# Coefficients stored as full rows once a half image, three coefficient buffers, and strips written out with constant waits, in a content-adaptive filter kernel

## The diff under test

The refined coefficients of a half image are gathered in one buffer of full rows (256 columns, not 130), and stored once both chunks are done: 64 stores of 512-byte rows where there were 128 with rows of 252 or 260 bytes. The buffer of norms shrinks to one row, with the other three taken from `coef`. Three coefficient buffers replace four; SyncE issues the load for strip s + 3 when the spreads of strip s are done, before it was when those of strip s - 1 were. All 32 strips of each blend are written out, and semaphores are waited for at constant values; strips, steps and buffers are numbered through all four images, where the numbering of buffers began again with each image. Where one blend follows another, the spreads run two steps ahead into the next image.

```diff
-KW_BUFS = 4
-KW_AHEAD = KW_BUFS - 1
-LOOP_STRIPS = SLOTS * OUT_BUFS
+SPREADS_AHEAD = 2
+KW_BUFS = 3
...
-    pieces = sb("pieces", [P, PARTS * KK, CHUNK], bf16)
-    norm = sb("norm", [P, 4, CHUNK])
+    pieces = sb("pieces", [P, PARTS * KK, W], bf16)
+    norm = sb("norm", [P, CHUNK])
...
-    def every_strip(eng, strip):
-
-        for j in range(SLOTS):
-            strip(0, j)
-        with eng.Fori(0, (STRIPS - 2 * SLOTS) // LOOP_STRIPS) as m:
-            for j in range(SLOTS, SLOTS + LOOP_STRIPS):
-                strip(m, j)
-        m, j0 = divmod(STRIPS - SLOTS, LOOP_STRIPS)
-        for j in range(j0, j0 + SLOTS):
-            strip(m, j)
...
-            def strip(m, j):
-                s = strip_of(m, j)
-                if not in_last(m) or j % SLOTS + KW_AHEAD < SLOTS:
-                    if not is_first(m, j):
-                        sp.wait_ge(spreaded, group(img, s))
-                    load_kw(img, m, j + KW_AHEAD)
...
-                if not in_last(m):
-                    sp.wait_ge(collected, COLLECTS_BEFORE + 2 * group(img, s + 1))
-                    load_quarters(nc.sync, img, m, j + SLOTS, range(QUARTERS // 2))
+            for strip in range(img * STRIPS, (img + 1) * STRIPS):
+                if strip + KW_BUFS in ahead:
+                    sp.wait_ge(spreaded, step_of(strip + 1))
+                    load_kw(strip + KW_BUFS)
+                if strip + SLOTS in ahead:
+                    sp.wait_ge(collected, CH * step_of(strip + 1))
+                    load_quarters(nc.sync, strip + SLOTS, range(QUARTERS // 2))
...
+            first, end = step_of(img * STRIPS), step_of((img + 1) * STRIPS)
+            if before[0] != "blend":
+                for g in range(first, first + SPREADS_AHEAD):
+                    spread(g)
+            for g in range(first, end):
+                if g + SPREADS_AHEAD < end or after[0] == "blend":
+                    spread(g + SPREADS_AHEAD)
+                multiply(g)
...
-            buf = j % OUT_BUFS
-            reused = img > 0 or not in_first(m) or j >= OUT_BUFS
-            if t == 0 and reused:
-                act.wait_ge(stored[buf], STORE_PARTS * 16 * (img * STORES_OF[buf] + m * (LOOP_STRIPS // OUT_BUFS) + j // OUT_BUFS))
...
+            buf = strip % OUT_BUFS
+            if strip >= OUT_BUFS:
+                if t == 0:
+                    act.wait_ge(stored[buf], STORE_PARTS * 16 * (strip // OUT_BUFS))
+                if t in (0, HALF_GROUPS) and (strip - OUT_BUFS + 1) % STRIPS:
+                    act.wait_ge(carried, carries(strip - OUT_BUFS + 1, int(t > 0)))
...
-            if n:
-                pool.wait_ge(coefs_stored, 16 * coef_stores(n))
-            high, mid, low = (pieces.rearrange("p (i part j) w -> p part i j w", i=K, part=PARTS)[:, part, :, :, 0:cols]
+            if wc == 0 and n:
+                pool.wait_ge(coefs_stored, 16 * coef_stores(img, ht - 1))
+            high, mid, low = (pieces.rearrange("p (i part j) w -> p part i j w", i=K, part=PARTS)[:, part, :, :, w0:w0 + cols]
...
+            if wc < len(CHUNK_COLS) - 1:
+                return
             for rows in COEF_ROWS:
                 turn = (ht * P + rows.start) % K
-                mine = pieces[rows, :, 0:cols]
                 dst = coefs[bass.ds(img, 1)].rearrange("n q h w -> (n h) q w")[
-                    ht * P + rows.start:ht * P + rows.stop:rows.step, :, w0:w0 + cols]
+                    ht * P + rows.start:ht * P + rows.stop:rows.step]
                 for i, end, to in ((0, K - turn, turn), (K - turn, K, 0)):
                     if i < end:
-                        nc.gpsimd.dma_start(dst[:, to * KK:(to + end - i) * KK], mine[:, i * KK:end * KK])\
+                        nc.gpsimd.dma_start(dst[:, to * KK:(to + end - i) * KK], pieces[rows, i * KK:end * KK])\
                             .then_inc(coefs_stored, 16)
                 yield
```

More of the change, by code:

```diff
@@ L64 @@
 STRIPS = H // SR
+STEPS = STRIPS * GROUPS
 KW_PITCH = W
@@ L76 @@
 RING = 4
-KW_BUFS = 4
-KW_AHEAD = KW_BUFS - 1
-LOOP_STRIPS = SLOTS * OUT_BUFS
-STORES_OF = [len(range(b, STRIPS, OUT_BUFS)) for b in range(OUT_BUFS)]
-IMAGE_GROUPS = STRIPS * GROUPS
+SPREADS_AHEAD = 2
+KW_BUFS = 3
 HALF_GROUPS = 3
+STORE_PARTS = 2
 CARRIES = 2 * (STRIPS - 1)
-STORE_PARTS = 2
 CHUNK_COLS = [9 * ZC, W - 9 * ZC]
@@ L92 @@
 COEF_STORES = [sum(1 + (0 < (ht * P + rows.start) % K) for rows in COEF_ROWS) for ht in range(H // P)]
-assert STRIPS == TILES and STRIPS % SLOTS == 0 and QROWS * IC == Q and 0 < LAST_COLS <= ZC
+assert STRIPS == TILES and STRIPS % SLOTS == 0 and QROWS * IC == Q
 assert GROUP * OR * ZC <= 512 and SLOTS_OF_SUMS * JK <= 512
@@ L231, in build, with coef_stores, step_of, strips_of @@
     stored = [sem(f"stored{b}") for b in range(OUT_BUFS)]
[L233 to L239, removed]
+    def coef_stores(img, ht=H // P - 1):
+        return img * sum(COEF_STORES) + sum(COEF_STORES[:ht + 1])
     def cols_of(t):
-        return GROUP_COLS if t < GROUPS - 1 else LAST_COLS
+        return min(GROUP_COLS, W - t * GROUP_COLS)
     def blocks_of(t):
-        return [ZC] * GROUP if t < GROUPS - 1 else [LAST_COLS]
+        return [ZC] * GROUP if t < GROUPS - 1 else [cols_of(t)]
+    def step_of(strip, t=0):
+        return strip * GROUPS + t
+    def strips_of(img, after):
+        return range(img * STRIPS, (img + 1) * STRIPS + (SLOTS if after[0] == "blend" else 0))
+    def carries(strip, part):
+        img, j = divmod(strip, STRIPS)
+        return img * CARRIES + 2 * (j - 1) + part + 1
     GATHERS_BEFORE = 2
[L248 to L251, removed]
     block = ctx.enter_context(nc.Block())
@@ L268, in schedule @@
             else:
-                blend(img, after, before[1] if before[0] == "scan" else None)
+                blend(img, before, after)
     def blends_before_scan(img):
         return sum(stage == "blend" for stage, _ in order[:order.index(("scan", img))])
-    def every_strip(eng, strip):
-        for j in range(SLOTS):
-            strip(0, j)
-        with eng.Fori(0, (STRIPS - 2 * SLOTS) // LOOP_STRIPS) as m:
-            for j in range(SLOTS, SLOTS + LOOP_STRIPS):
-                strip(m, j)
-        m, j0 = divmod(STRIPS - SLOTS, LOOP_STRIPS)
-        for j in range(j0, j0 + SLOTS):
-            strip(m, j)
@@ L286, in strip_of @@
[L286 to L309, removed]
@@ L311, in load_quarters, with store_rows @@
-    def load_quarters(queue, img, m, j, quarters):
+    def store_rows(queue, strip, part):
+        img, j = divmod(strip, STRIPS)
+        lo = SR // 2 if part else 1 if j == 0 else 0
+        hi = SR // 2 if not part else SR + 1 if j == STRIPS - 1 else SR
+        dst = bass.AP(out.tensor, img * (C * H * W) + (j * SR - 1 + lo) * W,
+                      [[H * W, P], [P * H * W, CH], [1, (hi - lo) * W]])
+        queue.dma_start(dst, out_rows[strip % OUT_BUFS][:, :, lo:hi, :].rearrange("p c y w -> p c (y w)"))\
+            .then_inc(stored[strip % OUT_BUFS], 16)
@@ L313, in load_quarters @@
+    def load_quarters(queue, strip, quarters):
+        img, j = divmod(strip, STRIPS)
         src = x[bass.ds(img, 1)].rearrange("n (g k) h w -> k g (n h w)", k=Q)
         for q in quarters:
-            at = m * (LOOP_STRIPS * SR * W) + (j * SR + q * QROWS) * W
-            queue.dma_start(strips_in[j % SLOTS][q * Q:(q + 1) * Q], src[:, :, bass.ds(at, QROWS * W)])\
-                .then_inc(strip_in[j % SLOTS], 16)
+            at = (j * SR + q * QROWS) * W
+            queue.dma_start(strips_in[strip % SLOTS][q * Q:(q + 1) * Q], src[:, :, at:at + QROWS * W])\
+                .then_inc(strip_in[strip % SLOTS], 16)
@@ L330, in enter_scan, with load_kw @@
             load_tile(img, 0, q)
-        def load_kw(img, m, j):
+        def load_kw(strip):
+            img, j = divmod(strip, STRIPS)
+            if j == 0:
+                sp.wait_ge(coefs_stored, 16 * coef_stores(img))
+                sp.wait_ge(cleared, 1)
             src = coefs[bass.ds(img, 1)].rearrange("n p h w -> p (n h) w")
-            lo = 1 if is_first(m, j) else 0
-            hi = OR - 1 if is_last(m, j) else OR
+            lo = 1 if j == 0 else 0
+            hi = OR - 1 if j == STRIPS - 1 else OR
+            at = j * SR - 1
             for a, b in KW_SPLIT:
[L338 to L347, removed]
+                nc.sync.dma_start(kw[strip % KW_BUFS][a:b, lo:hi, :], src[a:b, at + lo:at + hi, :])\
+                    .then_inc(kw_in[strip % KW_BUFS], 16)
         def scan(img, before, after):
@@ L355, in scan @@
             if after[0] == "blend":
-                for j in range(KW_AHEAD):
-                    first_kw(after[1], j)
+                for j in range(KW_BUFS):
+                    load_kw(after[1] * STRIPS + j)
             for q in range(SLOTS):
@@ L363, in scan, with blend @@
                 else:
-                    load_quarters(nc.sync, after[1], 0, q, range(QUARTERS // 2))
-        def blend(img, after, finish):
-            def strip(m, j):
-                s = strip_of(m, j)
```

(143 more changed lines are left out.)

81 lines of the change are left out of this document (34 added, 47 removed).

## The computation

```python
# x (4, 256, 256, 256) f32, w_comp (64, 256), w_gen (9, 64, 3, 3), b_gen (9,)
compressed = jnp.einsum('bchw,oc->bohw', x, w_comp)
logits = conv_general_dilated(compressed, w_gen, (1, 1), 'SAME') + b_gen[None, :, None, None]
kw = jax.nn.softmax(logits, axis=1)
kw = kw.reshape(B, H, W, 3, 3) * hamming2d
kw = kw / (kw.sum(axis=(-1, -2), keepdims=True) + 1e-08)      # nine coefficients for each pixel
xp = jnp.pad(x, ((0, 0), (0, 0), (1, 1), (1, 1)), mode='reflect')
agg = sum over i, j of xp[:, :, i:i + H, j:j + W] * kw[:, i * 3 + j][:, None]
return x + (x - agg)
```

## Baseline

| | before |
|---|---|
| median of 3 runs (lowest to highest) | 2344.3 us (2341.08 to 2345.82) |
| the profiled execution, its time and its span | 2339.57 us, 2337.8 us |
| TensorE matmul, weight load, busy | 2172.8 us (93%), 1740.4 us (74%) |
| VectorE, ScalarE, GpSimd, busy | 1479.3 us, 986.2 us, 1414.4 us |
| bytes moved, mean rate | 859.26 MB, 368 GB/s |
| instructions | 47211 |

### One profiled run, no edit

How to read it: one execution, slowest core, us unless ns; L and a number is a source line. 1 busy time by engine, 2 the same in 40 slices (tenths; PEclk the granted TensorE clock), 3 DMA queues, 4 the chain that set the end, 5 groups by cost and what they waited for, 6 DMA issues and landing times. The chain is left out here.

```text
span 2337.8 us, 47211 instructions
## 1 busy us (share of the span) xinstructions
PE 2172.8 (93%) x15040; PEld 1740.4 (74%) x15040; DVE 1479.3 (63%) x2651; ACT 986.2 (42%) x2145; POOL 1414.4 (61%) x1368
## 2 busy tenths in 40 slices
PE   8999999999899899999989889888889998998998
PEld 3555555555598899945569889788788897998997
DVE  1333434444687788723467777676767786887886
ACT  1222222222255555612235445445445564565565
POOL 1000499969879873439608994871989994343333
PEclk9999999999899999999999989999999999999999
DMA  9999999999899999999989999999999999999998
GB/s 388 353 343 352 363 362 364 375 344 367 271 362 377 394 358 412 415 423 376 354 269 361 373 399 321 316 371 354 353 358 409 383 397 382 376 412 403 375 412 324
DMA packets 273419, 859.26 MB, mean 368 GB/s; under 512 B 25520, under 2 KB 35360, under 8 KB 240448
## 3 DMA queue, kind: packets, MB, share of 16 engines
q1 hardware_dynamic: 114112, 420.88, 48.5%
q0 software_dynamic: 78720, 292.09, 32.1%
q10 hardware_dynamic: 80384, 143.68, 18.0%
HBM read 564.49 MB, written 292.03 MB: 366 GB/s over the span
## 5 line engine op out<-in xcount | busy, mean ns | idle before, releaser
L515 PE MATMUL bank<-band,shared 128*128 128x140 f32 x9728 | 1327.7, 288 | 101.5 <-ACT out_rows L618 94.3
L515 PEld LDWEIGHTS bank<-band,shared 128*128 128x128 f32 x9728 | 1300.4, 195 | 137.5 <-ACT out_rows L618 78.8
L618 ACT COPY out_rows<-bank 128x420 f32<-128x420 f32 (+1 forms) x1792 | 790.6, 468 | 710.8 <-PE bank L515 442.7
L767 DVE STREAM_TRANSPOSE shared<-x_rows 128x768 f32<-128x768 f32 (+1 forms) x896 | 794.6, 887 | 0.2 <-issue 0.2
L754 DVE TENSOR_TENSOR band<-bank,const_sb 128x420 f32<-128x420 f32 x768 | 439.2, 572 | 318.7 <-PE bank L500 293.6
L411 PE MATMUL bank<-x_rows,comp_sb 128*64 128x512 f32 x2048 | 497.9, 607 | 13.3 <-DMA x_rows<-x 12.9
L308 POOL DMA_DIRECT2D out<-out_rows x256 | 191.3, 747 | 368.5 <-ACT out_rows L618 314.3
L944 POOL TENSOR_TENSOR out_rows<-out_rows 128x504 f32<-128x504 f32 x248 | 318.5, 1284 | 148.8 <-ACT out_rows L618 141.8
L573 ACT COPY shared<-bank 128x512 f32<-128x512 f32 x256 | 149.7, 585 | 595.2 <-PE bank L411 580.1
L875 POOL TENSOR_TENSOR norm<-norm,const_sb 128x16 f32<-128x16 f32 (+3 forms) x128 | 372.9, 2913 | 7.0
L425 PEld LDWEIGHTS bank<-gen_sb,shared 128*128 128x128 f32 x2048 | 250.2, 191 | 163.3 <-issue 144.4
(11 more groups left out here) (47 smaller groups left out, 790.9 us busy)
## 6 DMA issues: line engine op xcount, KB each, us to landing
x_rows<-x SPq DMA_DIRECT2D x256, 1024.0 KB, 7.9
out<-out_rows POOLq DMA_DIRECT2D x248, 1024.0 KB, 13.7
x_rows<-x SPq DMA_DIRECT2D x256, 512.0 KB, 13.5
x_rows<-x ACTq DMA_DIRECT2D x256, 512.0 KB, 11.2
kw_strip<-coefs SPq DMA_DIRECT2D x120, 80.0 KB
planes<-map_rows ACTq DMA_DIRECT2D x96, 96.0 KB, 6.6
kw_strip<-coefs SPq DMA_DIRECT2D x120, 55.0 KB
out<-out_rows POOLq DMA_DIRECT2D x4, 1280.0 KB, 13.9
```

The costliest lines, as they stand in the source:

```text
L515: last = nc.tensor.matmul(o[:, :, b * ZC:b * ZC + cols], turned[r][:, b, c * P:(c + 1) * P], band[r][:, b, :, 0:cols], start=True, stop=Tr ...
L618: nc.scalar.copy(out_rows[buf][:, c, :, t * GROUP_COLS:t * GROUP_COLS + cols], blend_ps[(2 * (j * GROUPS + t) + c) % OUT_BANKS][:, 0:OR * ...
L767: nc.vector.transpose(turned[(j * GROUPS + t) % RING][:, 0:n].rearrange("p b c -> p (b c)"), bass.AP(x_rows[j % SLOTS], PAD + t * GROUP_CO ...
```

## On the chip

The edit hardly moved the run time (-0.43%).

The changed kernel takes 2332.62 us (2330.58 to 2337.44, 5 runs) beside 2344.19 us (2334.26 to 2345.82, 5 runs) for the kernel before. The ratio is 0.9957, with a 95% interval of 0.9941 to 0.9974: faster by 11.6 us. The profiled execution took 2337.44 us, with a span of 2335.7 us.

The account below looks back on a forecast made before the run. The prediction took the DMA engines and TensorE as close limits in the blending stages. Gains of 5 (stores), 9 (seams) and 2 us (register waits) summed to 16, giving 2328 us, between 2304 and 2350.

Parts of the forecast that it names:

- the turn of the loop: In the blends' strip loop: register waits become constants, counted as 2 us of gain; no stop at the turn was counted.
- the merged stores: Coefficient stores of the blends: the same 14 MB in half as many pieces shortens waits for output stores, 5 us gain.
- The seams: Where blend follows blend: continuous buffer numbering and spreads running ahead bring back 9 of 13.9 us of waits.
- the 46 us less of issuing on GpSimd: Blending stages: 64 fewer stores at 723 ns, counted as no gain because GpSimd idles for 190 us there.
- GpSimd's load does not set the pace: Blending stages: the last blend takes 363 us although GpSimd is busy for 131 us only, so its load was discounted.
- Three coefficient buffers: Coefficient loads in the blends: lead falls from about three strips to two, 22 us, expected to suffice.
- The rival that the forecast had feared: Coefficient loads land late, holding up TensorE 1 us every third strip, 43 us, ending at 2371; slower given 0.19.

## Looking back

### Why the prediction was right in its outcome, and where its steps missed

**The outcome.** The forecast was 2328 us, 16 us faster, within 2304 to 2350. The measured time is 2332.6 us, 11.6 us faster (ratio 0.9957, interval 0.9941 to 0.9974). The main cause of the gain is the turn of the loop, worth 15 us by itself, which had been given 2. That the sum came near is luck: this term was 13 us too small, and the merged stores, given 5 us of gain, cost some 10.

**The turn of the loop, sized at 2 us and measured at 15.** The forecast counted only register waits that become constants. With nothing but the strips written out, the kernel before took 2325.7 us beside 2341.1, ratio 0.9933 (0.9909 to 0.9957). That run has the constant waits in it too, but away from the turn ten strips of the last blend took 102.4 us before and 102.1 written out, so there the waits are worth next to nothing. Once in each of four blends the 12-strip loop turned back, and there the strip took 14.8 to 19.8 us where 10.2 is usual. In the last three blends TensorE stood for 3.8 to 6.2 us with nothing to wait for that the profile shows, in the first for 5.3 us behind a VectorE that stood so. The granted clock's mean was 0.66 to 0.82 over the strip, and 1.00 when written out. The trace before had these stops in two rows, 15.2 and 4.1 us of TensorE's waits "for issue", all at turns from 1250 us on, and the forecast did not ask where they lay. The packets of the instruction queue come under 7 us apart at the four turns alone, two of them within the last stop, and nowhere once the strips are written out. That the engines waited for these packets is likely, but no row names it. The Trainium skill, page "Runtime: NRT & Kernel Launch", section "Instruction fetch mechanics", has that a taken branch to code outside the two pages at hand has to fetch it by DMA before it goes on. The trace agrees: the gap of 6.17 us stands at the first matmul behind the turn, with two instruction packets of 16384 bytes in it, and is gone without the loop.

**The seams, sized at 9 us and measured at 7.** This step held: buffers numbered anew with each image bring buffer 0 back after two strips, so that ScalarE waits for a store. With the old seams put back in the changed kernel it took 2339.5 us, ratio 0.9989 beside 0.9957. What the numbering and what the spreads across the seam bring was not taken apart.

**The stores, sized at 5 us of gain: alone a gain of 0 to 7 us, in the changed kernel a loss of some 10, with GpSimd's schedule kept a gain of 16.** Merged alone, on the kernel before, they gave a ratio of 0.9985 (0.9968 to 1.0001), which holds the forecast. Split again in the changed kernel they gave 2323.5 us, ratio 0.9914, faster than merged. But merging also shortened GpSimd's schedule. With five empty steps in the place of the stores that are gone, so that the schedule is that of the split stores, the merged ones took 2309.2 us, ratio 0.9844. What the 46 us less of issuing on GpSimd, which the forecast counted as nothing, have of this 0.7% and what the longer rows have was not taken apart. And the reason given was wrong: only 1632 packets under 512 bytes went away, as most of them hold 4 bytes, and nearly all the short rows already left joined in packets of some 4 KB. The Trainium skill, page "DMA: Bandwidth & Descriptors", section "Specifications", gives 512 bytes as the least transfer at full rate. No run here shows a price for shorter rows by themselves, as each that made the rows of 252 and 260 bytes whole at 512 also halved the number of stores.

**"GpSimd's load does not set the pace": the step that failed outright.** It was read from the last blend, said to take 363 us like the others, though GpSimd is busy for only 131 us in it. But 363 us was the width of the stretch looked at. Counted from blend to blend, the last three took 403.5, 383.0 and 348.6 us before, and only the last has no refining. How much of this difference is GpSimd's is not shown, but the equal times that the step rested on are not there. And GpSimd's work is not even. While it refines it fills a strip (58.1 of 62.5 us in five strips) and falls behind with the output stores, which it issues itself; when it is done it is busy for 4 us of 10 (48.7 of 123.4 us). The merged stores took away five steps between two chunks of coefficients, in which it had caught up. So the lag of its stores behind the strip's end went from at most 10 us in the second chunk of the first blend to 19, against some 20 us in which a buffer must be free again. Empty steps put in their place took the changed kernel from 2332.6 to 2309.2 us with five (ratio 0.9844, 0.982 to 0.9868) and 2304.8 with six (ratio 0.9817). So the missing pause costs the changed kernel 1.1 to 1.4%, more than the change gained. That it costs it by late stores is read from the first blend and not shown for the others. Two steps gave 0.9866 and three 0.9846, so most of it comes with the first strip of pause. Why the gain grows so little from there, and how much the later start of the second chunk shares in it, was not taken apart.

**Three coefficient buffers: no cost, as forecast.** With four buffers and the earlier load the changed kernel took 2333.0 us, ratio 0.9953 beside 0.9957. TensorE's waits for coefficients rose from 4.3 to 16.1 us with the change, but they are 16.8 us with four buffers, so it isn't the third buffer that brings them. The rival that the forecast had feared, coefficient loads that land late and hold up TensorE to 2371 us, did not come.

**Where the rest of the gain went.** Loop and seams save 41 us in the six strips where they lay. Alone they are worth 15 and 7 us. In the last blend DMA takes part of it back: the twelve strips behind the loop's turn took 131.9 us in place of 123.4, at a DMA share above 1 in both, once no stop had let transfers catch up. The rest of the 19 us that are missing was not followed. 15 and 7 less the 10 of the merging leaves 12 us, beside the 11.6 measured.

### What to carry to other kernels

Find where gaps lie before averaging them: four gaps of 4 to 6 us at one place of the code are a cause of their own, and four at random are not. Time the stages themselves: equal windows have equal lengths whatever runs in them. Busy time averaged over a stage hides stretches in which an engine is full; an engine that also issues the stores then returns buffers late, and the measure of that is the lag from the end of a tile to the issue of its store, against the time until the buffer is needed again. Removing cheap steps from such an engine's schedule can remove the pause in which it catches up, so its heavy pieces have to be spread anew, and a run that keeps the schedule tells what the removed steps themselves were worth.

### What the runs showed of the hardware that was not expected

- A loop's turn over 12 strips of code stopped TensorE for 3.8 to 6.2 us, with the DMA engines at a share of 0.86 to 1.04 over the strip, which ran at a mean granted clock of 0.66 to 0.82 of full speed. Written out, the strips ran at 1.00.
- In the kernel with the loop, 16384-byte packets of the instruction queue start under 7 us apart at the loop's four turns alone, where the median is 14.8 us; without the loop they never do.
- Rows of 252 and 260 bytes of a GpSimd-issued store mostly leave joined, in packets of 4284 and 4160 bytes, which took 249 and 291 ns in the mean, where the 4096-byte packets of the same queue took 162 (the kernel before).
- Nearly all packets under 512 bytes (23872 of 25520) are of 4 bytes, so that count says little about short rows.
